# Regrouping the score matmuls and the three weighted waves of an attention quad

### Which function is being tuned?

```python
# x: (4, 1024, 256), ctx: (4, 154, 256); q, k, v have 16 heads of 16
s = softmax(einsum('blhd,bmhd->blmh', q, k) * SCALE, axis=2)
res = einsum('blmh,bmhd->blhd', s, v)
denom = sqrt(sum(s * s, axis=2))[..., None]
res = res / denom
x = x + res
...
x = x + ffn(layernorm(x))        # router, top 1024 rows of each expert, gelu
```

### Which lines change?

The three waves get names. Main and rest are issued one behind the other after the quad's third score, in the first slot; the squares' wave is issued after the sixth score, in the third slot; the second slot has none. The scores are issued three, two and one to a slot in place of two each. In the second slot the four maxima are placed singly around the scores. The wave that closes the accumulation in `OB` is now that of the squares.

```diff
-            def weighted(quad, r):
+            MAIN, SQUARES, REST = range(3)
+            WAVES = ((MAIN, REST), (), (SQUARES,))
+
+            def weighted(quad, part):
...
-                    score_group(quad, 2 * r, parity)
+                    if r == 0:
+                        score_group(quad, 0, parity)
                     if left is not None:
                         scores_for_maxima(left[0], left[0] + 2, MAXB, FIRST_GROUPS)
                     if k is not None:
                         scores_for_maxima(k, k + 1)
-                    score_group(quad, 2 * r + 1, parity)
+                    score_group(quad, (1, 3, 5)[r], parity)
                     if left is not None:
                         scores_for_maxima(left[0] + 2, left[1], MAXB, FIRST_GROUPS)
+                    if r == 1:
+                        if k is not None:
+                            scores_for_maxima(k + 1, k + 2)
+                        score_group(quad, 4, parity)
...
                     if k is not None:
-                        scores_for_maxima(k + 1, k + 3)
+                        scores_for_maxima(k + (2 if r == 1 else 1), k + 3)
                     if slot == 3 and parity == 0:
                         tally.wait(v_ready, tally.n["v_ready"])
+                    if r == 0:
+                        score_group(quad, 2, parity)
                     if quad > 0 or has["finish"]:
-                        weighted((quad - 1) % NQUAD, r)
+                        for part in WAVES[r]:
+                            weighted((quad - 1) % NQUAD, part)
...
-            weighted(NQUAD - 1, 0)
-            for quad in (0, 1):
+            weighted(NQUAD - 1, MAIN)
+            weighted(NQUAD - 1, REST)
+            for quad in range(NQUAD - 1):
                 last_outputs(quad)
-            weighted(NQUAD - 1, 1)
-            last_outputs(2)
-            weighted(NQUAD - 1, 2)
+            weighted(NQUAD - 1, SQUARES)
             last_outputs(3)
```

More of the change, by code:

```diff
@@ L1021, in score_group @@
                           qs[parity][:, pair, :], start=True, stop=True).then_inc(score_full, 1)
-            def weighted(quad, r):
+            MAIN, SQUARES, REST = range(3)
+            WAVES = ((MAIN, REST), (), (SQUARES,))
+            def weighted(quad, part):
                 base = tally.n.get("exp_done", 0)
-                if r == 0:
+                if part == MAIN:
                     tally.wait(o_copied, tally.n.get("o_copied", 0))
@@ L1035, in weighted @@
                                   stop=False)
-                    elif r == 1:
-                        tally.next(sq_done)
-                        pe.matmul(to, cf[:, C_SUM:C_SUM + 32], sq[:, (quad % 2) * 4 + j, :],
+                    elif part == REST:
+                        n = TILES.index((j // 2, 2))
+                        tally.wait(exp_done, base + n + 1)
+                        pe.matmul(to, vrem[:, h, :], ex[:, (quad % 2) * 6 + n, :],
                                   start=False, stop=False)
                     else:
-                        n = TILES.index((j // 2, 2))
-                        tally.wait(exp_done, base + n + 1)
-                        last = pe.matmul(to, vrem[:, h, :], ex[:, (quad % 2) * 6 + n, :],
+                        tally.next(sq_done)
+                        last = pe.matmul(to, cf[:, C_SUM:C_SUM + 32], sq[:, (quad % 2) * 4 + j, :],
                                          start=False, stop=True)
-                if r == 2:
+                if part == REST:
+                    tally.add(exp_done, 6)
+                if part == SQUARES:
                     last.then_inc(av_done, 1)
-                    tally.add(exp_done, 6)
                     tally.add(o_copied)
```

### What did one profiled run look like?

One profiled execution on the slowest core, in us unless ns is written; L12 is line 12 of the kernel. 1 busy time (PEld: TensorE's weight loads), 2 busy tenths in 40 slices (PEclk: granted clock), 3 DMA queues, 4 the chain that ended last, 5 costly groups with the idle time before them and its releaser, 6 DMA issues.

```text
span 778.3 us, 13789 instructions
## 1 busy us (share of the span) xinstructions
PE 704.9 (91%) x4488; PEld 511.2 (66%) x4489; DVE 596.2 (77%) x1299; ACT 367.4 (47%) x713; POOL 405.9 (52%) x435
## 2 busy tenths in 40 slices
PE   6799999899989989620799999999999999999996
PEld 3544445445444533510479889798897988979896
DVE  6687877878877876678796886968869688796662
ACT  2347677576757667353062351523515234152430
POOL 3254586667656576222607537285472854727215
PEclk9699999999999999655599999999999999999999
DMA  8553573548243560300305434254342543425203
GB/s 220 136 148 88 121 200 96 144 108 216 81 123 85 152 216 21 120 3 0 109 1 130 94 96 59 70 130 93 96 60 67 134 88 101 58 67 134 35 11 45
DMA packets 58697, 76.94 MB, mean 99 GB/s; under 512 B 7168, under 2 KB 46080, under 8 KB 58624
## 3 DMA queue, kind: packets, MB, share of 16 engines
q1 hardware_dynamic: 45888, 58.85, 27.4%
q0 software_dynamic: 12288, 16.79, 13.0%
q10 hardware_dynamic: 480, 0.79, 0.5%
HBM read 38.12 MB, written 16.78 MB: 71 GB/s over the span
## 4 chain that ended last, share of the span: by engine, by line
PE 77%; DVE 13%; POOL 4%; issue 3%; DMA 1%; ACT 1%; DVEq 0%; POOLq 0%; ACTq 0%
PE bank L1315 24%; PE bank L1331 23%; PE bank L1001 5%; PE bank L1020 5%; PE bank L1034 3%; PE bank L1038 3%; PE bank L1043 3%; DVE copies L1675 2%; PE bank L1294 2%; PE bank L985 2%; PE bank L972 2%; PE bank L1058 2%; DVE kst L1404 1%; DVE maxes L1436 1%; DVE bn L1367 1%
## 5 line engine op out<-in xcount | busy, mean ns | idle before, releaser
L1331 PE MATMUL bank<-w2s,hid 128*128 128x256 f32 x1536 | 192.2, 285 | 0.0
L1315 PE MATMUL bank<-xt,w1s 128*128 128x512 f32 x768 | 189.6, 402 | 1.5 <-DVE xt L1813 1.5
L1903 POOL TENSOR_TENSOR sq<-ex 128x512 f32<-128x512 f32 x128 | 140.3, 1112 | 92.2 <-ACT ex L731 91.7
L1331 PEld LDWEIGHTS bank<-w2s,hid 128*128 128x128 f32 x1536 | 187.0, 192 | 0.7
L1315 PEld LDWEIGHTS bank<-xt,w1s 128*128 128x128 f32 x768 | 143.5, 191 | 32.9 <-issue 1.9
L917 ACT ACTIVATE hact<-bank,b1c 128x512 f32<-128x512 f32 x128 | 88.2, 689 | 104.6 <-PE bank L1315 104.6
L1436 DVE TENSOR_REDUCE maxes<-bank 128x3 f32<-128x462 f32 (+1 forms) x192 | 102.4, 580 | 32.2 <-PE bank L1001 31.5
L1992 POOL TENSOR_TENSOR carrier<-carrier 128x1 f32<-128x1 f32 x72 | 31.9, 443 | 159.9 <-DVE tok_next L1790 106.0
L2012 POOL DMA_INDIRECT out_dram<-y,tok_now x64 | 105.4, 1647 | 14.4 <-issue 9.6
L1825 DVE TENSOR_TENSOR hid<-hact,hid 128x512 fp32r<-128x512 f32 x128 | 109.4, 855 | 2.2
L907 ACT ACTIVATE xt<-bank 128x512 fp32r<-128x512 f32 x32 | 19.1, 599 | 144.1 <-PE bank L1294 144.1
(11 more groups left out here) (194 smaller groups left out, 902.4 us busy)
## 6 DMA issues: line engine op xcount, KB each, us to landing
w1raw<-w_dram SPq DMA_DIRECT2D x8, 1024.0 KB, 8.1
w2raw<-w_dram SPq DMA_DIRECT2D x8, 1024.0 KB, 5.5
qs<-qhi SPq DMA_DIRECT2D x60, 128.0 KB, 3.5
ks<-kst SPq DMA_DIRECT2D x96, 48.0 KB, 2.0
xc<-x_dram SPq DMA_DIRECT2D x8, 512.0 KB, 4.0
xr<-x_dram SPq DMA_DIRECT2D x8, 512.0 KB, 5.3
out_dram<-x SPq DMA_DIRECT2D x8, 512.0 KB, 5.5
x2n_rows<-x2n SPq DMA_DIRECT2D x8, 512.0 KB, 3.4
```

What stands on the lines that cost most here:

```text
L1315: last = pe.matmul(HIDB[k % 4][:, :], w1s[a][:, at:at + P], xt[b][:, d, h * CT:(h + 1) * CT], start=(i == 0 and d == 0), stop=(i == 2 and ...
L1331: last = pe.matmul(YB[n % 2][:, 0:D], hid[a][:, m, n * P:(n + 1) * P], w2s[b][:, m * D:(m + 1) * D], start=(m == 0 and i == 0), stop=(m == ...
L1903: pool.tensor_tensor(sq[:, (quad % 2) * 4 + 2 * i + part, :], e, e, ALU.mult)\
```

### What were the times without the change?

| what | value |
|---|---|
| median of 3 runs | 776.2 us (775.37 to 778.92) |
| profiled execution: own time, span | 780.16 us, 778.3 us |
| TensorE busy, share of the span | 704.9 us, 91% |
| VectorE busy | 596.2 us, 77% |
| ScalarE busy | 367.4 us, 47% |
| GpSimd busy | 405.9 us, 52% |
| chain that ended last: TensorE, VectorE | 77%, 13% |

### What did the forecast say?

It took TensorE as the engine ending last almost everywhere in attention, ScalarE close behind; 776.2 - 12.4 + 9.6 + 2 = 775.4 us, predicted as 775.5 us, no measurable change, range 768 to 784.

### What happened to the run time?

Slower: a run takes 1.0% more time than it did.

| what | before | after |
|---|---|---|
| median | 776.88 us (4 runs) | 787.31 us (785.46 to 788.29, 4 runs) |
| ratio, 95% interval | | 1.0102 (1.0076 to 1.0129) |
| profiled execution: own time, span | 780.16 us, 778.3 us | 786.66 us, 784.8 us |
| TensorE busy | 704.9 us | 695.7 us |
| mean granted clock, 35 to 320 us | 0.97 | 1.00 |

The kernel became slower by 1.0%. Each span is one execution: that of before took 780.16 us, more than any of its four timed runs (775.37 to 778.92 us), so the spans differ by less than the medians.

What follows compares the result with a forecast made beforehand.

Steps and rivals of the forecast that it cites:

- The gain: One of three wave turns per quad goes, with its slow restart: 0.3 to 0.5 us, likely 0.4, at most 12.4 us.
- the holes: Waits of a quad's third and sixth scores for exponentials; where maxima and turns stand there, no loss was counted.
- the way to the other side: VectorE's maxima starve during the doubled wave, TensorE waits for their banks in prepared quads: half of 12.4 lost, near 782 us.
- The loss in the last quads: Last quad of each chunk: third score waits for first exponential, wave some 1.2 us later; 8 x 1.2 = 9.6 us.
- 2 us more in the last chunk: Extra loss counted in the last chunk, which prepares no next one: 2 us.
- 776.2 + 11.6: 776.2 us is the time from which the forecast's sum started, before subtracting 12.4 and adding 9.6 and 2.

### Why was the prediction wrong?

**The result and its main cause.** No measurable change was forecast, 775.5 us; the kernel took 787.31 us, 1.0102 of before. The main cause is the new order in the quads with no maxima between the scores: the last quad of every chunk and all of the last chunk. With the order of before put back there alone, the kernel took 1.0029 of before (781.64 us); the changed kernel, measured again, took 1.0092. TensorE's idle time before scores went from 2.0 to 10.2 us with the change and back to 2.0 us with that order. The second cause is the first quad of a chunk: with the order of before put back there too, the kernel took 0.9992.

**The gain failed.** This is the step that the forecast had wrong. It set 0.4 us for each of 31 joined pairs of waves, 12.4 us, and counted no loss in quads where maxima and turns fill the holes. The joined pair takes 0.99 + 0.86 us, so the second wave is 0.13 us shorter, and one turn is spared; what that turn was worth by itself no row separates. But in a prepared quad VectorE stood idle for 1.35 us during the pair, its eight maxima behind it came in one run, and TensorE waited for their banks: the chain passes 0.30 us of issue and 0.64 us of VectorE there. The quad took 8.55 us before and after. The forecast named this as the way to the other side, and let it take half of the 12.4 us; in the quads with maxima it took all. With the new order in the second and third quads of the seven preparing chunks alone, 5.6 us of gain by the forecast, the kernel took 0.9992 (0.9977 to 1.0007): a draw. In its trace the stretch from the queries to the next turning of the maxima, with two such quads and the clock at 1.00, took 23.84 us against 23.70.

**The loss in the last quads was seen, but sized too high.** The forecast said that the third score would wait for the first exponential there, 1.2 us a chunk and 9.6 us in eight chunks, and 2 us more in the last chunk: 11.6 us. The trace has 0.71 and 0.45 us of such waits in a chunk without a key projection, which is the 1.2 us. Where a key projection stands behind the fourth and fifth score, it covers the second wait. Over the attention the waits before scores grew by 8.2 us, and about 5 to 6 us of time came back with the old order in those quads (1.0029 against 1.0092 and 1.0102). That 776.2 + 11.6 lies near the measured 787.31 us is partly luck: a loss that was sized too high stands in for the missing step below.

**A step was missing: the wave that changed its stretch.** In the first quad of a chunk the change moves one wave (rest) from behind the query projection to ahead of it. Two kernels that differ in these first quads alone show the price: both have the old order in the last quads and the last chunk and the new one in the second and third quads. With the new order in the first quads too, the stretch from the turning of the maxima to the queries took 10.08 us against 8.99: ahead of the queries TensorE sets the pace, so the wave costs its full time there. Behind the queries ScalarE sets the pace, with the queries' copies and the normalised rows, and the stretch from the queries to the next turning of the maxima went only from 23.84 to 23.53 us. So 1.09 - 0.31 = 0.78 us was lost without any work being added. Over the three chunks that do not follow a key projection it is 2.5 us; the medians, 1.0029 against 0.9992, differ by 2.9 us. That these stretches are the whole of it is not shown: behind two of the key projections the traces go the other way, 38.2 us against 39.7 and 39.4, for there the clock fell only in the kernel with the old first quads, whose trace is the slowest of its ten runs. The 0.85 us hole that the trace of the changed kernel shows behind the queries is a sign of this, not a cause that one can fill: with the squares' wave put into the hole, the rows were turned 7.40 us behind the queries instead of 7.43, and the kernel became slower, 1.0142.

**Taking a wait away is not the same as gaining its time.** With a third score bank in the last quads of the seven preparing chunks most of the wait there went. The stretch from the turning of the maxima to the queries fell from 11.49 to 10.47 us, where the old order had 10.08: the bank was most of that loss. But the kernel took 1.0086, not to be told from 1.0092. The traces show where the six stretches' 5.8 us went: 3.4 us behind two of the key projections, and 1.2 to 2.0 us from the last turning of the maxima on, where TensorE waited 2.62 us in one piece and its clock then fell for longer. After a key projection VectorE decides when the maxima can go on: 21.06 us behind the turning of the maxima before the change, 21.11 after it, 21.05 with the third bank. Time won ahead of that point only becomes idle time, and idle time can cost the clock. Within the kernel with the third bank, from that point to the next turning of maxima one chunk took 18.77 us, with the clock at 1.2 GHz for 3.4 us of it, and the next such chunk 17.17 us at 2.4 GHz throughout.

In the trace of before, the granted clock fell there from 2.4 to 1.2 GHz for a while, behind 2.57 us of idle TensorE; the rows are windows of before (the third column from the end is the granted clock, 1.00 for 2.4 GHz):

```profile
219.00:222.00 3.00, 2.00 (x6) 1.57 (x7) 2.86 (x6) 0.61 (x2) 0.97 (x3) 0.68 0.39 83
222.00:226.00 4.00, 4.00 (x24) 2.76 (x23) 1.80 (x5) 2.11 (x4) 1.89 (x2) 0.81 0.90 206
```

In the changed kernel the idle time there came in two pieces, 0.85 and 1.55 us, with work between, and the clock stayed at 1.00:

```profile
225.00:228.00 3.00, 2.38 (x15) 1.95 (x15) 2.65 (x7) 2.02 (x5) 2.02 (x3) 1.00 0.50 109
228.00:231.00 3.00, 3.00 (x22) 1.23 (x21) 1.31 (x3) 1.07 (x2) 1.08 (x2) 1.00 0.90 206
```

In these traces the stretch from the queries to the next turning of maxima, behind a key projection, fell from 27.95 to 25.23 us. Of the 2.72 us, 1.37 only moved: the stretch ahead of the queries grew by that much (11.68 to 13.05), up to a point that VectorE sets. The other 1.4 us lie behind that point, where the clock differs. How much of this is in the medians is not shown, since the trace of before was slower than its timed runs. The Trainium skill, page "TensorE: Matmul & The Clock Gate", section "HAM oscillation — how this bites in real kernels", tells of a kernel that waits for a transfer after each short group of matmuls and starts every group at the lower clock. This case's traces agree in part: 0.50 for the 6 us behind a wait of 2.62 us in the kernel with the third bank, but 1.00 behind one of 2.47 us in the same trace.

**What stays open.** With three banks in the last quads and the old order in the first, the kernel still took 1.0070. Beside the kernel that took 0.9992, its trace loses in two places. From the turning of the maxima to the queries it took 9.37 us against 8.99 in a chunk without a key projection, so the joined waves cost time in the last quads even with a third bank. Behind two of the key projections TensorE stood idle for about 4.06 us in front of VectorE, against about 2.57, and its clock stood at 1.2 GHz for 6.8 us, against 3.4. From one turning of the maxima to the next these two chunks were 1.4 and 2.0 us longer. No run held the clock up there, so how much of the 0.7% is the clock was not settled, and neither was why VectorE was ready 0.8 us later. The 2.9 us of the new wait for the last maxima stayed in the kernel that took 0.9992, so they were outweighed there; they were not tried by themselves.

### What carries over to other kernels?

Before joining work that TensorE does in turns, ask of each stretch which engine sets its pace, and whether the joined work is what fed that engine or hid its delay. A wave taken from a stretch that another engine bounds and put into one that TensorE bounds costs its full time, though the work is the same. A ring of two banks bears only as many results in a row as there are banks, unless something long stands between; and a wait removed counts only if no point further on has its time set by another engine.

### What did the runs show of the hardware?

TensorE's granted clock fell behind most of the longer waits, but one length of wait did not decide it. In the trace of before, behind one wait of 2.57 us the next windows had 0.68 and 0.81. With the third bank, behind 2.62 us in the last chunk it was 0.50 for 6 us; one chunk's wait of 2.48 us was followed by 0.71, and the wait of 2.47 us two chunks later by 1.00. In the changed kernel it was 1.00 behind waits of 0.85 and 1.55 us with a wave and maxima between them, yet in the last chunk, behind a wait of 1.1 us, it stayed at 1.00 in one trace and had 0.74 in the other.

What the lower clock cost can be read where only the clock differs: the same code of the last chunk took 29.26 us with none of it, 30.12 us with 3.4 us of it and 31.27 us with 6.1 us of it.

A second column-tiled wave directly behind a first took 0.86 us against 0.99 us by the chain that ended last.
